# Query and output products of a cross-attention kernel spread over the five slots of a tile, with the input transpose one slot earlier and the preparation reordered

## The edit

In a tile's loop:

- TensorE: the 30 text products of a tile's output were spread as 5, 10, 10 and 5 over slots 0 to 3 (half 0 first). Now the second half of the columns goes first: 15 in slot 0, 10 in slot 1, 5 in slot 2, and all four image products in slot 2. The query products of tile n + 2 were 60 in slot 4 and 15 in slot 0 of tile n + 1; now chunks 4 and 0 (30 products) are in slot 3, and chunks 1 to 3 (45) in slot 4.
- SyncE: the read of the stacked queries is issued in slot 1 instead of slot 2, the transpose of the input in slot 2 instead of slot 3.
- GpSimd takes the low part of the input ahead of the scaling of the text part. ScalarE and VectorE split chunk 4 of the queries in slot 4 instead of slot 0 of the next tile.

In the preparation: the first two tiles of x are loaded ahead of the key weights and normalised at once, into space of later tables; the maximum over the key weights is taken ahead of the context factors; the tables of batch 1 are filled after the loop has begun, by VectorE ahead of its first slot and by ScalarE in slots 0 to 3 of tile 0.

```diff
-        x_spare = area[:, cut[0]:cut[0] + C]
...
@@ -303,7 +302,7 @@
             eng.wait_ge(job_act, by_act(len(jobs) - 1))
             eng.wait_ge(job_dve, by_dve(len(jobs) - 1))
             eng.wait_ge(wsplit_lo, 2)
-            eng.wait_ge(tables_ready, 3)
+            eng.wait_ge(tables_ready, 2)
...
+        early_rows = wv_hl[:].rearrange("p a b c -> p (a b c)").bitcast(F32).rearrange("p (n c) -> p n c", n=2)
+        early_junk = wo_hl[:].rearrange("p a k c -> p (a k c)").bitcast(F32)[:, 0:2 * C].rearrange(
+            "p (n c) -> p n c", n=2)
+
         def unit_row(n):
 
 
-            return x_junk if known(n) and n == 1 else x_hat
+            return early_rows[:, n] if before(n, 2) else x_hat
 
...
+            def load_x(n, u):
+                sp.dma_start(x_in[:, u, :], x_t[n]).then_inc(ld_x[u], 16)
+
+            load_x(0, 0)
+            load_x(1, 1)
             w_k_chunks = w_k.rearrange("(c p) n -> p c n", p=P)
             sp.dma_start(w_stage[:, 0, 0:EC // 2], w_k_chunks[:, 0:EC // 2]).then_inc(ld_k_head, 16)
             sp.dma_start(w_stage[:, 0, EC // 2:EC], w_k_chunks[:, EC // 2:EC]).then_inc(ld_k, 16)
-            def load_x(n, u):
-                sp.dma_start(x_in[:, u, :], x_t[n]).then_inc(ld_x[u], 16)
-
-            load_x(0, 0)
-            load_x(1, 1)
             sp.dma_start(w_stage[:, 1], w_v.rearrange("(c p) n -> p c n", p=P)).then_inc(ld_v, 16)
             sp.dma_start(wq_sb, w_q.rearrange("(c p) n -> p c n", p=P)).then_inc(ld_q, 16)
             sp.dma_start(wo_sb, w_out.rearrange("(c p) n -> p c n", p=P)).then_inc(ld_out, 16)
...
                 if not before(n, 1):
-                    sp.wait_ge(q_psum[1], n)
-                    sp.sem_inc(xT_go, 1)
+                    for bank in range(2):
+                        sp.wait_ge(q_psum[bank], n)
+                        sp.sem_inc(xT_go, 1)
...
+                    if g == 1 and queries_next:
                         stack_queries(n + 1, 1 - u)
-                    if g == 3 and loads_ahead(n):
+                    if g == 2 and loads_ahead(n):
                         transpose_x(n + 2)
...
+            unit_rows(0, 0)
+            unit_rows(1, 1)
             across(0, N_CTX)
             across(1, N_WK)
             nc.gpsimd.memset(t_rest[:], 0.0).then_inc(zeroed, 1)
-            inputs_read(pool)
-            unit_rows(0, 0)
-            unit_rows(1, 1)
             across(2, N_WV)
...
             def residual(n, u):
                 pool.wait_ge(ld_res[u], (n - u + 2) * 8)
+                pool.wait_ge(diff_ready, n + 1)
                 nc.gpsimd.tensor_tensor(x_res[:, u, :], x_res[:, u, :], bias_sb[:], ALU.add
                                         ).then_inc(res_ready, 1)
 
+                    if g == 2 and loads_ahead(n):
+                        x_low(n + 2)
                     if g == 2 and not before(n, 1):
                         text_part(n - 1, 1 - u)
-                    if g == 2 and loads_ahead(n):
...
-                nc.scalar.activation(x_spare if before(n, 2) and n else x_junk, x_in[:, u, :], ACT.Square, scale=X_UP ** -1, accum_out=x_sq[:, u:u + 1]
+                nc.scalar.activation(early_junk[:, n] if before(n, 2) else x_junk, x_in[:, u, :], ACT.Square, scale=X_UP ** -1, accum_out=x_sq[:, u:u + 1]
...
-            def rest_values(b):
+            def rest_values(b, quarters):
 
                 for hl in range(2):
+                        for q in quarters:
                             rows = slice(32 * q, 32 * q + TR)
                             pairs = slice(h * NPR // 2, (h + 1) * NPR // 2)
...
+            for n in range(2):
+                row_squares(n, n)
+                if k == job_at("v")[3]:
+                    act.wait_ge(xsq_ready, 2)
...
-                if k == job_at("kT")[0]:
+                if k == job_at("v")[0]:
                     inputs_read(act)
-                    for n in range(2):
-                        row_squares(n, n)
                 if k == job_at("v")[0]:
                     x_high(0)
...
-                    rest_values(0).then_inc(tables_ready, 1)
-                if k == job_at("wv")[0]:
-                    rest_values(1).then_inc(tables_ready, 1)
+                    rest_values(0, range(4)).then_inc(tables_ready, 1)
...
-                        beside = g == 0 and not before(n, 1) and not (known(n) and n + 1 >= NT)
+                        beside = g == 4 and loads_ahead(n)
                         exps(i + 1, 1 - par, (g + 1) % NG, u if g < NG - 1 else 1 - u,
-                             (n + 1, 1 - u) if beside else None)
+                             (n + 2, u) if beside else None)
                         rest_high(i + 1, 1 - par, (g + 1) % NG)
...
+                    if before(n, 1) and g < 4:
+                        rest_values(1, (g,)).then_inc(tables_ready, 1)
...
+                    dve.wait_ge(ld_k_head, 16)
+                    dve.wait_ge(ld_k, 16)
+                    largest(N(M0 + N_WK), w_stage[:, 0].rearrange("p a n -> p (a n)")).then_inc(part_max, 1)
...
-                    dve.wait_ge(ld_k_head, 16)
-                    dve.wait_ge(ld_k, 16)
-                    magnitude(N_WK, 1, w_stage[:, 0], R_WK)
+                    magnitude(N_WK, 1, None, R_WK)
...
+            def norm_tables(b):
+
+                for hl in range(2):
+                    last = nc.vector.tensor_copy(t_main[:, hl, b, :, D:W],
+                                                 repeated(g_nat[:, hl, b:b + 1, 0:W - D], 1, HEADS))
+                    for q in range(4):
+                        rows, r = slice(32 * q, 32 * q + TR), slice(32 * b, 32 * b + TR)
+                        last = nc.vector.tensor_copy(
+                            t_rest[rows, hl, b, :, q % 2, D:WR],
+                            repeated(g_rest[r, hl:hl + 1, 0:WR - D], 1, NPR))
+                return last
+
             def row_factors(n, u):
 
                 dve.wait_ge(xrn_ready, n + 1)
@@ -1009,16 +1028,7 @@
                     dve.wait_ge(job_dve, by_dve(k))
                     stack_ip_keys(LO, nc.vector.tensor_copy).then_inc(ip_stacked, 1)
                     dve.wait_ge(zeroed, 6)
-                    for hl in range(2):
-                        for b in range(B):
-                            last = nc.vector.tensor_copy(t_main[:, hl, b, :, D:W],
-                                                         repeated(g_nat[:, hl, b:b + 1, 0:W - D], 1, HEADS))
-                            for q in range(4):
-                                rows, r = slice(32 * q, 32 * q + TR), slice(32 * b, 32 * b + TR)
-                                last = nc.vector.tensor_copy(
-                                    t_rest[rows, hl, b, :, q % 2, D:WR],
-                                    repeated(g_rest[r, hl:hl + 1, 0:WR - D], 1, NPR))
-                    last.then_inc(tables_ready, 1)
+                    norm_tables(0).then_inc(tables_ready, 1)
...
                 cols = slice(half * HALF, (half + 1) * HALF)
-                dve.wait_ge(y_psum, 2 * n + half + 1)
+                dve.wait_ge(y_psum, 2 * n + 2 - half)
...
+            norm_tables(1).then_inc(tables_ready, 1)
...
-                    if g == 0 and not before(n, 1) and not (known(n) and n + 1 >= NT):
-                        q_low(n + 1, 1)
+                    if g == 4 and loads_ahead(n):
+                        q_low(n + 2, 1)
                     if g in (2, 3) and not before(n, 2):
-                        add_residual(n - 2, u, g - 2)
+                        add_residual(n - 2, u, 3 - g)
                     if not (known(i) and i < 1):
...
-                if 0 in chunks:
-                    pe.wait_ge(ld_xT, 16 * (n + 1))
+                pe.wait_ge(ld_xT, 16 * (n + 1))
...
-                if chunks[-1] == CC - 1:
-                    last.then_inc(q_psum[1], 1)
+                    if k == CC - 1:
+                        last.then_inc(q_psum[1], 1)
...
-                    if h == 0 and (o_part, w_part) == PASSES[0]:
+                    if h == 1 and (o_part, w_part) == PASSES[0]:
                         pe.wait_ge(ld_text, 16 * (n + 1))
...
-                if h == 0:
+                if h == 1:
                     pe.wait_ge(ld_pip, 16 * (n + 1))
...
+                if known(n) and n == TPB:
+                    pe.wait_ge(tables_ready, 7)
...
-                    if g == 0 and not before(n, 1) and not (known(n) and n + 1 >= NT):
-                        queries(n + 1, (4,))
                     out_b = b - 1 if first_pair and b else b
                     if g == 2 and not before(n, 2):
+                        image_product(n - 2, 1, out_b)
+                        text_product(n - 2, 0, PASSES[2:])
                         image_product(n - 2, 0, out_b)
-                    if g == 3 and not before(n, 2):
-                        text_product(n - 2, 1, PASSES[2:])
-                        image_product(n - 2, 1, out_b)
                     if not (known(i) and i < 1):
```

(53 more changed lines are left out.)

## The program it belongs to

```python
def l2norm(x): return x / max(sqrt(sum(x * x, -1)), 1e-12)

# x (2, 2048, 640), ctx (2, 154, 1024), mask (2048,), 20 heads of 32, all float32
text, ip = ctx[:, :-4], ctx[:, -4:]                       # 150 and 4 tokens
q = heads(x @ W_q)
k_t, v_t = heads(text @ W_k), heads(text @ W_v)
probs_t = softmax(q @ k_t.T * 32 ** -0.5)                 # (2, 20, 2048, 150)
text_out = probs_t @ v_t
k_ip, v_ip = heads(ip @ W_k_ip), heads(ip @ W_v_ip)
sem = l2norm(probs_t @ text) @ l2norm(ip).T               # (2, 20, 2048, 4)
probs_ip = softmax(q @ k_ip.T * 32 ** -0.5 + 0.5 * sem) * mask[:, None]
out = (text_out + probs_ip @ v_ip) @ W_out + b_out + x
```

## Where the time went without the edit

| | us | share of the span |
|---|---|---|
| profiled execution, its own time | 820.88 | |
| span of the profile | 819.1 | |
| TensorE matmul busy | 706.3 | 86% |
| TensorE weight load busy | 596.0 | 73% |
| VectorE busy | 658.5 | 80% |
| ScalarE busy | 584.2 | 71% |
| GpSimd busy | 448.5 | 55% |
| in the stretch 250 to 750 us: TensorE busy | 458.77 | 92% of the stretch |
| the same stretch: VectorE busy | 435.10 | 87% |
| the same stretch: ScalarE busy | 408.03 | 82% |
| chain that ended last: TensorE | | 34% |
| chain that ended last: VectorE, "issue", ScalarE, DMA | | 16%, 11%, 10%, 6% |

### One profiled run, no edit

The page is one execution under the profiler, slowest core; times in us unless marked ns, Lnnn a source line. Parts: engine busy times, 40 slices in busy tenths (PEclk is TensorE's granted clock), DMA queues, the critical chain, the costliest instruction groups (busy, mean ns, idle before and its releaser), DMA issues.

```text
span 819.1 us, 24498 instructions
## 1 busy us (share of the span) xinstructions
PE 706.3 (86%) x7773; PEld 596.0 (73%) x7773; DVE 658.5 (80%) x2522; ACT 584.2 (71%) x1657; POOL 448.5 (55%) x506
## 2 busy tenths in 40 slices
PE   4995857788989899999899988998989998989785
PEld 3663737677878787878788877777878787878663
DVE  5555866788888888888888888888888888888872
ACT  1123747778878787888788887877878787878750
POOL 1310002666566666666666666666666666666553
PEclk9997879999999999999999999999999999999988
DMA  8565233565555665656566766655565665655421
GB/s 316 214 192 157 66 100 83 114 135 122 143 134 142 143 145 140 145 140 146 138 151 148 145 143 136 154 143 144 147 147 147 144 147 144 147 134 134 111 68 52
DMA packets 187938, 114.78 MB, mean 140 GB/s; under 512 B 149016, under 2 KB 165416, under 8 KB 187888
## 3 DMA queue, kind: packets, MB, share of 16 engines
q1 hardware_dynamic: 187888, 114.15, 56.5%
HBM read 57.38 MB, written 20.97 MB: 96 GB/s over the span
## 4 chain that ended last, share of the span: by engine, by line
PE 34%; DVE 16%; issue 11%; ACT 10%; DMA 6%; POOL 4%; SPq 4%; DVEq 1%; ACTq 0%; POOLq 0%
PE ps L1307 10%; PE ps L1334 9%; DVE area L1056 5%; ACT area L698 5%; ACT area L809 5%; PE ps L1352 4%; DMA area<-q_back 4%; PE ps L1295 4%; PE ps L1283 3%; DVE area L1036 3%; SPq L422 2%; PE ps L1343 2%; PE ps L1319 2%; SPq L411 2%; DMA xT<-x_hl 2%
## 5 line engine op out<-in xcount | busy, mean ns | idle before, releaser
L809 ACT ACTIVATE area<-ps,area,row_c 128x150 f32<-128x150 f32 x640 | 256.7, 487 | 1.2
L698 ACT ACTIVATE area<-ps 128x512 f16<-128x512 f32 (+4 forms) x400 | 171.3, 431 | 97.9 <-PE ps L1352 27.1
L1334 PE MATMUL ps<-t_main,area 128*128 128x187 f16 x1920 | 186.8, 246 | 6.4 <-ACT area L698 4.4
L593 POOL TENSOR_TENSOR area<-area 128x128 f16<-128x128 f32 x160 | 67.8, 424 | 226.0 <-ACT area L698 218.7
L1334 PEld LDWEIGHTS ps<-t_main,area 128*128 128x128 f16 x1920 | 160.2, 98 | 22.1 <-issue 16.2
L1056 DVE CUSTOM_DVE_ANT_0 area<-ps,area 128x150 f32<-128x150 f32 x640 | 161.2, 308 | 16.2 <-PE ps L1343 15.8
L1307 PE MATMUL ps<-wo_hl,area 128*128 128x320 f16 x960 | 154.5, 304 | 16.1 <-DVE area L877 8.3
L1283 PE MATMUL ps<-xT,wq_hl 128*128 128x128 f16 x2400 | 150.4, 224 | 14.8 <-DMA xT<-x_hl 14.8
L1036 DVE TENSOR_REDUCE area<-ps 128x4 f32<-128x600 f32 x160 | 124.6, 779 | 44.8 <-PE ps L1295 38.2
L1283 PEld LDWEIGHTS ps<-xT,wq_hl 128*128 128x128 f16 x2400 | 143.9, 100 | 16.3 <-issue 12.3
L1047 DVE TENSOR_TENSOR area<-ps,area 128x512 f16<-128x512 f32 x160 | 109.9, 687 | 26.2 <-ACT area L698 25.1
(11 more groups left out here) (105 smaller groups left out, 825.1 us busy)
## 6 DMA issues: line engine op xcount, KB each, us to landing
area<-q_back SPq DMA_DIRECT2D x128, 160.0 KB, 3.2
x_in<-in_x SPq DMA_DIRECT2D x32, 320.0 KB, 3.2
q_back<-area SPq DMA_DIRECT2D x32, 320.0 KB, 2.2
area<-in_x SPq DMA_DIRECT2D x32, 320.0 KB, 3.1
out<-area SPq DMA_DIRECT2D x32, 320.0 KB, 2.3
area<-area SPq DMA_TRANSPOSE x224, 2.3
area<-in_L_xattn_W_k SPq DMA_DIRECT2D x2, 1280.0 KB, 10.2
area<-in_L_xattn_W_v SPq DMA_DIRECT2D x1, 2560.0 KB, 17.7
```

The source lines that it names most:

```text
L698: return nc.scalar.activation(o, i, ACT.Copy, scale=scale)
L809: last = nc.scalar.activation(e[:, g, j, :], src, ACT.Exp, bias=s_bias[:, par, j // 2, j % 2:j % 2 + 1], scale=row_c[:, u:u + 1])
L1334: nc.tensor.matmul(ps[:, BANK_N + pr, hh * W:(hh + 1) * W], eT[:, par, e_part, j * P:(j + 1) * P], t_main[:, t_part, b, g * HG + j, :], st ...
```

## Forecast, written ahead of the run

The prediction took TensorE, the chain from scores to exponentials, and VectorE to limit a 21.4 us tile in turns. From 820.4 us it took 5 off for the loop and 1 for the preparation: 814 us, range 797 to 833.

## Measured

The edit cost 2.8% of the run time.

The changed kernel takes 842.79 us (median of 4 runs, 841.19 to 846.24) against 820.38 us before (818.01 to 822.92, 4 runs): ratio 1.0278, 95% interval 1.0233 to 1.0324, so it is slower by 22 us. The profiled execution spans 840.2 us.

What follows compares the result with a forecast made beforehand.

Steps and rivals of the forecast that it cites:

- the strongest way to the other side: Input transpose lands late, VectorE's long tail of slot five starts 0.7 us later each tile: 834 us; slower overall 0.34.
- A wait of 1 to 2 us in slot four in place of the old one: Slot four: TensorE's queries wait 1 to 2 us for the input transpose, replacing slot five's wait for the stacked queries.
- My sum: SyncE's issues in a row from 504.55 us: input transpose landed at 514.9, TensorE free for the queries near 513.0.
- the stacking: SyncE's issue of the stacked queries' reads, ahead of the next rest transpose and the input transpose, taken as 2.90 us.
- The 30 queries end 0.7 us late, and slot five gives back 0.9 us: Slot four's queries end near 516.6 instead of scores at 515.88; slot five loses 0.9 us; -0.2 us per tile.
- The old wait for the queries should go: TensorE's wait before slot five's scores for the stacked queries, 0.94 us a tile, goes with stacking issued one slot earlier.
- Uncertain by 0.6 us a tile: Uncertainty put on the loop's gain of -0.2 us per tile, about -5 us over 30 tiles.
- 1 us net off from the preparation: Preparation: half of ScalarE's and VectorE's table copies move into the first tile, partly hidden, rows normalised earlier; 1 us off.

## Review

### Why the prediction was wrong

The forecast was 814 us, range 797 to 833, with a 0.47 chance of faster; measured were 842.8 us. It had the late input transpose with VectorE's long tail behind it as the strongest way to the other side, and gave that 834 us.

**The main cause.** In the changed kernel one closed loop of waits sets the tile. In the undisturbed loop (575 to 705 us, where the tiles repeat evenly) a tile takes 21.77 us against 21.12 us before. It can be read from the chain of the kernel after, from one input transpose to the next (start, us, what; not every line is shown):

```profile
655.10 3.38 DMA xT<-x_hl
...
658.52 1.85 PE ps L1293 x30
660.37 0.27 PE ps L1305 x4
660.63 0.45 PE ps L1362 x4
...
662.12 0.29 ACT area L702
...
662.88 0.78 DVE area L1066 x7
663.66 0.17 DVE area L1095
...
665.70 0.68 DVE area L879
...
666.55 0.79 DVE area L1046
...
667.70 1.59 ACT area L813 x4
...
669.78 0.43 POOL area L597
...
670.38 1.18 SPq L426
...
671.69 1.17 SPq L442
...
673.06 0.43 SPq L415
...
675.19 1.18 SPq L426
...
676.71 3.37 DMA xT<-x_hl
```

The input transpose lands (3.4 us), and TensorE makes the 30 query products that the change put in front of slot five's scores (1.85 us). Then comes slot five up to the end of the maxima of slot one (from 660.4 to 667.4, 7.0 us): 2.1 us of scores, transposes and ScalarE's part, and 4.9 us of VectorE with its tail. ScalarE and GpSimd finish a group (to 670.4, 3.0 us), and SyncE issues the rest transpose, the image transpose, the four reads of the stacked queries and another rest transpose ahead of the next input transpose (to 676.7, 6.3 us). The sum is 21.6 us for this tile; the next takes 21.9 us. Before, all query products of a tile stood behind the scores of slot five, so VectorE's work in that slot did not wait for the input transpose, and TensorE hardly did either. From 350 to 650 us of the kernel before:

```profile
PE ps L1283 <- DMA xT<-x_hl: 1.2, 1, 1.2
```

The loop was open.

**The loop is shown by cutting it at one place and shortening it at two.** Each took back the 22 us of the loss or more. Cut: with the query products reading data that no transpose overwrites (tile 1's, so the output is no longer that of the reference), TensorE never waits for the input transpose, and the kernel took 815.3 us, its tile 21.00 us. Shortened: with 15 of the 30 query products back behind the scores of slot five 820.3 us. There the wait of 0.6 us for the input transpose stayed in every tile, and the tile lost 0.84 us, about the time of the 15 products. Shortened by more: with the last four small operations of VectorE's tail moved from slot five into the next slot one 807.6 us, 13 us less than the kernel before. The tile lost 1.2 us and the wait for the input transpose was gone in nearly all tiles. No link is the cause alone; with the old placing of the query products the same new issue order kept the old tile of 21.12 us, so the placing closed the loop. The new placing alone on the kernel before was not tried.

**"A wait of 1 to 2 us in slot four in place of the old one": right in kind.** It is 0.6 us in the undisturbed loop and 1.8 to 2.9 us around the change of batch. My sum took the stacking at 2.90 us from the one tile that I read; nearly all others have 1.85 us. The same tile gave the old wait as 1.82 us and I priced it at the mean of 0.94 us, but in the undisturbed loop it was 3.6 us in six tiles, 0.6 us each.

**"The 30 queries end 0.7 us late, and slot five gives back 0.9 us": the step that failed.** This step gave -0.2 us a tile (-6 us over 30 tiles, put at -5); measured are +0.65 us. Both of its terms were off. The first term: slot four grew by 1.5 us, not 0.7. The sum laid out one tile from a fixed start of SyncE's issues, 504.55 us. In the changed kernel that start itself hangs on slot five of the tile before, and so on the last input transpose. It also compared with a tile where TensorE had waited 1.82 us for the stacked queries, against 0.6 us in the undisturbed loop. The second term: TensorE's slot five did shrink, from 5.46 to 4.42 us, but slot one grew by 0.4 us, so the pair gave back 0.65 us. The sum went along TensorE, and in slots five and one VectorE decides. From the scores of slot five to the start of the maxima of slot one it takes 6.5 us in the mean (6.35 and 6.65 in turn), and the same 6.5 us with 15 query products back in slot five, where TensorE's slot five lasts 5.25 us; the pair is then only 0.2 us longer. About half of the 0.65 us is no merit of the new distribution: the one line that makes GpSimd's bias addition wait shortened the pair by 0.32 us in the kernel before. The prediction had named VectorE's tail, but only as a risk, and not asked in which slot TensorE's time was free.

**"The old wait for the queries should go": it went, and was worth nothing in the undisturbed loop.** With the new issue order alone on the kernel before, slot four lost 0.26 us and slot five gained 0.26 us, and the tile stayed at 21.12 us. That order made the whole kernel 6.3 us faster all the same (by the ratio), by its first tiles.

**"Uncertain by 0.6 us a tile": true of the undisturbed loop, where the loss was 0.65 us, but not elsewhere.** From the input transpose of tile 15 to that of tile 22 the kernel took 12.8 us more than before, of which seven tiles at 0.65 us explain 4.6 us. In that stretch the input transpose landed as late as 5.4 us after its issue and slot four lasted up to 7.8 us:

```profile
544.09 5.37 DMA xT<-x_hl
549.51 1.85 PE ps L1293 x30
```

The kernel without the wait for the input transpose took 152.6 us from tile 15 to tile 22, the changed kernel 158.6, the one before 145.8; by these single executions that wait explains about half of the 12.8 us (6.1 us). The other half was not isolated. It does not come with any of the three parts that were tried alone on the kernel before: the new issue order took 144.8 us there, the new preparation 145.6 us and the wait of the bias addition 146.9 us.

**"1 us net off from the preparation": too small, right in sign.** Alone it gave 2.7 us. The prediction gave the new issue order only the wait for the stacked queries, and GpSimd's wait nothing. The three parts measured alone on the kernel before (preparation, issue order, the wait of the bias addition) gave 2.7, 6.3 and 7.4 us by their ratios. If they added up, which wasn't tried, they would be worth 16 us, and the new placing of TensorE's products would then have cost some 38 us (22 + 16).

### What to carry to other kernels

Before moving work ahead of something else on an engine, follow what is now released later all the way round to the same point a tile on: a transfer with slack may become a link of a closed loop, and then every link's length, its DMA's landing time and the order of issues included, is paid in every tile. Look for the slot where the engine is idle because another one is long, and put the work there; here slot five and not slot four was where query products cost little. A loop can also be shortened at another link: with four small operations of VectorE taken out of it, the change that had lost 22 us became 13 us faster than the kernel before. Take durations from several tiles, not from one, and compare two traces at a point that the change has not moved.

### What the runs showed of the hardware

A small VectorE operation can last as long as the GpSimd operation that it meets. In the kernel before, the 128x80 float32 subtraction (two inputs from SBUF) took 0.24 us when it started before GpSimd's 128x640 bias addition and 1.57 us when it started 0.06 us after it:

```profile
646.14 1.57 DVE L1096 TENSOR_TENSOR area<-area 128x80 f32<-128x80 f32 x1
...
646.08 1.54 POOL L586 TENSOR_TENSOR area<-area,bias_sb 128x640 f32<-128x640 f32 x1
...
625.38 0.24 DVE L1096 TENSOR_TENSOR area<-area 128x80 f32<-128x80 f32 x1
...
625.48 1.55 POOL L586 TENSOR_TENSOR area<-area,bias_sb 128x640 f32<-128x640 f32 x1
```

The Trainium skill, "SBUF — State Buffer", section "SBUF: two separate sides", says that VectorE and GpSimd share a port pair; of a VectorE operation with two SBUF inputs and a GpSimd operation that reads SBUF, the one that starts first holds it for its whole instruction while the other is blocked. The trace agrees for VectorE: 0.24 us and 1.57 us hang on less than 0.2 us of starting order. That the subtraction holds GpSimd back in turn is hardly to be seen: an addition that started 0.1 us behind it took the same 1.55 us, and 1.60 to 1.62 us in three tiles where it started 0.02 to 0.05 us behind it. With GpSimd held back by a semaphore until the subtraction is done the kernel was 7.2 us faster. The addition then met a later operation, the 128x20 multiplication with the mask, which took 0.55 to 0.67 us there and in the changed kernel, and ended 0.03 to 0.04 us after the addition each time. In the kernel before, it took 0.23 to 0.24 us where the addition had long ended and 0.34 to 0.35 us where it had not, so it lost less time than the subtraction.

The transpose of the input, always the same 128x1280 float16, landed 3.4 us after its issue in the undisturbed loop, and 4.8 and 5.4 us for the two issued at 519 and 544 us. Packets of the two instruction queues are in the trace of that stretch (5 and 5 from 490 to 572 us) and none from 570 to 760 us; whether they are the reason was not tried.
